# A fused transformer block: the calls behind step 50 of its attention in another order, and the squares of the last FFN all on ScalarE

**Profile.** The page is one execution under the profiler, slowest core; times in us unless marked ns, Lnnn a source line. Parts: engine busy times, 40 slices in busy tenths (PEclk is TensorE's granted clock), DMA queues, the critical chain, the costliest instruction groups (busy, mean ns, idle before and its releaser), DMA issues.

```text
span 845.9 us, 19016 instructions
## 1 busy us (share of the span) xinstructions
PE 705.9 (83%) x5912; PEld 518.1 (61%) x5980; DVE 755.6 (89%) x1782; ACT 699.6 (83%) x2207; POOL 530.5 (63%) x954
## 2 busy tenths in 40 slices
PE   2774796886616799999999999999998878889997
PEld 2333474555303577777777777777776656656665
DVE  4799888998886999999999999999999799997654
ACT  2563798999985999999999999999998877765542
POOL 4713452455308999889899898898976557456200
PEclk9986898998959999999999999999999999999999
DMA  9512000002090264535355446354543525630001
GB/s 246 187 50 100 1 1 1 2 1 100 16 183 11 53 99 85 93 73 97 76 91 86 81 87 94 75 91 82 89 76 62 95 47 110 107 69 26 1 26 51
DMA packets 175684, 61.74 MB, mean 73 GB/s; under 512 B 155616, under 2 KB 173280, under 8 KB 175328
## 3 DMA queue, kind: packets, MB, share of 16 engines
q1 hardware_dynamic: 172656, 57.78, 34.1%
q10 hardware_dynamic: 2928, 2.75, 1.2%
HBM read 16.46 MB, written 2.10 MB: 22 GB/s over the span
## 4 chain that ended last, share of the span: by engine, by line
DVE 38%; PE 12%; ACT 10%; issue 6%; POOL 3%; DMA 0%; POOLq 0%; DVEq 0%; SPq 0%; ACTq 0%
DVE c_parts L2845 8%; DVE c_smax L2827 8%; DVE c_rs L2794 4%; PE c_p_s L2084 4%; ACT c_p_s L2296 3%; DVE err L222 3%; DVE vf_lo L2863 3%; DVE c_rc L2789 3%; DVE c_qT_lo L2818 3%; PE c_p_y L2100 2%; PE c_p_o L2100 2%; ACT c_parts L2309 2%; ACT c_junk L2271 2%; DVE off L187 1%; PE c_p_q L1950 1%
## 5 line engine op out<-in xcount | busy, mean ns | idle before, releaser
L2296 ACT ACTIVATE c_p_s<-c_p_s,c_nbias,c_qrms 128x192 f32<-128x192 f32 (+1 forms) x256 | 166.9, 768 | 12.8 <-POOL c_nbias L2618 12.7
L2309 ACT ACTIVATE c_parts<-c_p_s,c_rinv 128x192 bf16<-128x192 f32 (+1 forms) x256 | 131.6, 690 | 4.6 <-DVE c_rinv L2836 4.3
L2845 DVE SCALAR_TENSOR_TENSOR c_parts<-c_p_s,c_rinv,c_parts 128x192 bf16<-128x192 f32 (+1 forms) x256 | 110.8, 477 | 4.0 <-ACT c_parts L2309 3.9
L2296 ACT ACTIVATION_READ_ACCUMULATOR c_p_s<-c_p_s,c_nbias,c_qrms 128x1 f32 x256 | 107.0, 435 | 0.0
L1998 PE MATMUL c_p_s<-c_kT,c_qT_hi 128*128 128x128 bf16 (+1 forms) x512 | 102.0, 250 | 0.0
L2827 DVE TENSOR_REDUCE c_smax<-c_p_s 128x1 f32<-128x192 f32 (+1 forms) x256 | 95.4, 416 | 2.3 <-PE c_p_s L1998 2.1
L2271 ACT ACTIVATE c_junk<-c_p_q 128x128 bf16<-128x128 f32 x256 | 81.5, 502 | 10.6 <-PE c_p_q L1950 10.6
L2553 POOL TENSOR_TENSOR c_rot<-c_rc,c_rs 128x512 f32<-128x512 f32 x64 | 82.0, 1282 | 6.2 <-DVE c_rs L2794 3.5
L2570 POOL TENSOR_TENSOR c_rms<-c_mean,neghalf 128x5 f32<-128x5 f32 x64 | 75.6, 1181 | 0.7
L2271 ACT ACTIVATION_READ_ACCUMULATOR c_junk<-c_p_q 128x1 f32 x256 | 74.3, 433 | 0.0
L2045 PE MATMUL c_p_y<-wo_hi,vf_hi 128*128 128x256 bf16 x256 | 69.8, 273 | 3.9 <-DVE vf_lo L2863 3.0
(11 more groups left out here) (260 smaller groups left out, 2832.2 us busy)
## 6 DMA issues: line engine op xcount, KB each, us to landing
X<-in_x ACTq DMA_DIRECT2D x4, 512.0 KB, 11.4
vc<-in_wq SPq DMA_DIRECT2D x1, 2048.0 KB, 7.5
vc<-in_wo SPq DMA_DIRECT2D x1, 2048.0 KB, 7.9
vc<-a_zero SPq DMA_DIRECT2D x2, 1024.0 KB, 9.2
c_pT<-c_parts SPq DMA_TRANSPOSE x128, 3.3
out<-X SPq DMA_DIRECT2D x8, 256.0 KB, 2.5
vc<-in_up SPq DMA_DIRECT2D x2, 512.0 KB, 8.8
vc<-in_down SPq DMA_DIRECT2D x2, 512.0 KB, 12.6
```

What stands on the lines that cost most here:

```text
L2296: last = nc.scalar.activation(s, s, ACT.Exp, bias=nbias[:, n % 4, t:t + 1], scale=qrms[:, 2 * j + i, t:t + 1], accum_out=rsum[:, n % 4, t: ...
L2309: last = nc.scalar.activation(parts[:, j % 2, i, at], p_s[n % 3][:, at], ACT.Copy, scale=rinv[:, n % 4, t:t + 1])
L2845: last = nc.vector.scalar_tensor_tensor(parts[:, j % 2, i, ALL + OFF[t]:ALL + OFF[t] + ROW[t]], p_s[n % 3][:, at], rinv[:, n % 4, t:t + 1] ...
```

**Old kernel.**

| what | value |
|---|---|
| time, median of 3 runs | 849.64 us (847.38 to 850.88) |
| the profiled execution's own time | 848.03 us |
| its span on the core | 845.9 us |
| busy over the span | PE 83%, DVE 89%, ACT 83%, POOL 63% |
| chain that ended last, by engine | DVE 38%, PE 12%, ACT 10%, issue 6%, POOL 3% |

**Task.**

```python
x = x + _L0_xattn_ref(_layernorm(x), ctx_2048, mask)
x = x + _L0_ffn_ref(_layernorm(x), up_kernel, up_bias, down_kernel, down_bias)
x = x + _L1_xattn_ref(_layernorm(x), ctx_2048, wq, wk, wv, wo, wk_ctx, wv_ctx, q_norm_w, k_norm_w)
x = x + _L1_ffn_ref(_layernorm(x), w_fc, w_proj)

# _L1_xattn_ref: 16 query heads, 4 key heads, head size 128, 64 context keys
q, k = rope(rms_norm(q)), rope(rms_norm(k))
scores = einsum('blhd,bmhd->bhlm', q, k_full) * scale + mask
out = einsum('bhlm,bmhd->blhd', softmax(scores), v_full).reshape(B, L, -1) @ wo

# _L1_ffn_ref
for s in SHRINKS:                     # 16 of them, for each block of 64
    deq = clip(round(wb / (base * s)), -15, 15) * base * s
    err = sum((deq - wb) ** 2); keep the s with the least err
h = maximum(x @ deq(w_fc).T, 0.0)     # 256 -> 1024
return (h * h) @ deq(w_proj).T        # 1024 -> 256
```

**Patch.** Three things are changed. The written-out lists of all engines behind step 50 have their calls in another order. All 24 squares of FFN groups 1 to 3 leave DVE's list and go to ACT's as `g_square`, so that ACT does 32 of them. In `LateSearch` the table that gives a trial its buffer of `off` is another one from trial 53 on, and the numbering of the totals follows the new calls; the loops up to step 50 issue the same calls in the same order. Of the lists only the parts around the start of the FFN are shown.

```diff
@@ -138,7 +138,7 @@
 
 
 
-    LAST, RINGS = 52, 55
+    LAST, RINGS, LATER = 52, 55, 2
 
     def __init__(self, nc, sb, sem, name, first, ahead):
         super().__init__(nc, sb, sem, name, first)
@@ -151,13 +151,13 @@
             if not late:
                 self.made_at[n] = made + 1
             self.near_of[n] = n % 4 if n >= self.RINGS else 2 + n // 2 % 2 if late else made % 2
-            self.off_of[n] = n % 3 if n >= self.RINGS else 1 + n // 2 % 2 if late else 0
+            self.off_of[n] = (0, 2, 1)[n % 3] if n > self.LAST else 1 + n // 2 % 2 if late else 0
             for table, before in ((self.near_of, self.near_before), (self.off_of, self.off_before)):
                 before[n] = max((m for m in range(n) if table[m] == table[n]), default=None)
         self.total_at = {}
         for s in range(-ahead, units):
-            for n in (s + ahead - 1, s + ahead - 3):
-                if 0 <= n < units and self.is_late(n) == (n == s + ahead - 3):
+            for n, late in ((s + ahead - self.LATER, True), (s + ahead, False)):
+                if 0 <= n < units and self.is_late(n) == late:
                     self.total_at[n] = len(self.total_at) + 1
 
     def is_late(self, n):
@@ -1923,7 +1923,7 @@
         STEPS = NP * NB
...
         STEPS = NP * NB
         FIRST, CUT = -8, 50
         EARLY, LOADED = 8, STEPS - 4
-        find = LateSearch(nc, sb, sem, "c", NB, EARLY)
+        find = LateSearch(nc, sb, sem, "c", 8, EARLY)
 
         def within(op):
 
@@ -2111,144 +2111,144 @@
                 project_q(s + 8)
                 score(s + 4, 1)
             project_kv(57)
+            turn_q(56)
             finish(49)
+            project_q(58)
             finish(50)
-            project_q(58)
             score(54, 0)
+            values(51)
+            project_kv(58)
+            project_q(59)
             score(54, 1)
-            values(51)
...
+            score(63, 0)
+            score(63, 1)
             w_turn(1)
-            score(62, 1)
-            score(63, 0)
+            z_turn(1, 0)
             values(61)
-            w_turn(2)
-            score(63, 1)
-            finish(60)
             up(0, 0)
-            up(0, 1)
             finish(61)
             values(62)
+            w_turn(2)
+            up(0, 1)
+            finish(62)
+            values(63)
             w_turn(3)
+            z_turn(1, 1)
             up(0, 2)
+            finish(63)
             up(0, 3)
-            values(63)
-            finish(62)
             w_turn(4)
-            finish(63)
+            down(0, 0)
+            down(0, 1)
+            down(0, 2)
+            up(0, 4)
+            down(0, 3)
             w_turn(5)
-            up(0, 4)
-            down(0, 0)
-            w_turn(6)
             up(0, 5)
-            down(0, 1)
             up(0, 6)
             up(0, 7)
-            w_turn(7)
-            down(0, 2)
-            down(0, 3)
-            down(0, 4)
-            z_turn(1, 0)
-            down(0, 5)
-            down(0, 6)
-            z_turn(1, 1)
-            down(0, 7)
             up(1, 0)
             up(1, 1)
-            z_turn(2, 0)
+            w_turn(6)
             up(1, 2)
             up(1, 3)
-            z_turn(2, 1)
             up(1, 4)
+            w_turn(7)
             up(1, 5)
             up(1, 6)
+            down(0, 4)
+            down(0, 5)
+            z_turn(2, 0)
+            down(0, 6)
+            down(0, 7)
+            z_turn(2, 1)
+            up(1, 7)
             down(1, 0)
-            z_turn(3, 0)
             down(1, 1)
             down(1, 2)
             down(1, 3)
             down(1, 4)
             down(1, 5)
-            up(1, 7)
-            up(2, 0)
-            up(2, 1)
...
-            up(2, 3)
-            up(2, 4)
-            up(2, 5)
-            up(2, 6)
             down(1, 6)
             down(1, 7)
+            up(2, 0)
+            z_turn(3, 0)
+            up(2, 1)
+            up(2, 2)
+            down(2, 0)
+            z_turn(3, 1)
+            up(2, 3)
+            down(2, 1)
+            up(2, 4)
+            down(2, 2)
+            down(2, 3)
+            up(2, 5)
+            down(2, 4)
+            up(2, 6)
             up(2, 7)
+            down(2, 5)
             up(3, 0)
             up(3, 1)
+            down(2, 6)
             up(3, 2)
-            down(2, 0)
-            down(2, 1)
...
             g_high(0, 5)
             rectify(0, 6)
+            g_square(0, 6)
+            g_high(0, 6)
             rectify(0, 7)
-            g_square(0, 6)
-            w_high(7)
-            g_high(0, 6)
+            rectify(1, 0)
             g_square(0, 7)
             g_high(0, 7)
-            z_high(1, 0)
-            z_high(1, 1)
-            rectify(1, 0)
             rectify(1, 1)
+            w_high(6)
+            g_square(1, 0)
+            rectify(1, 2)
+            g_square(1, 1)
+            rectify(1, 3)
+            w_high(7)
+            g_high(1, 0)
+            g_high(1, 1)
             z_high(2, 0)
-            g_high(1, 0)
-            rectify(1, 2)
+            g_square(1, 2)
+            g_high(1, 2)
+            rectify(1, 4)
+            g_square(1, 3)
             z_high(2, 1)
-            rectify(1, 3)
-            g_high(1, 1)
-            rectify(1, 4)
-            g_high(1, 2)
+            g_high(1, 3)
...
+            rectify(3, 5)
             g_high(3, 3)
-            rectify(3, 5)
             rectify(3, 6)
+            g_square(3, 5)
             rectify(3, 7)
             g_high(3, 4)
             g_high(3, 5)
+            g_square(3, 6)
+            g_square(3, 7)
             g_high(3, 6)
             g_high(3, 7)
 
@@ -2619,16 +2644,15 @@
                                         ).then_inc(bias_done, 1)
 
             @within
-            def find_shrink(n):
-                find.late_shrink(pool, n // find.UNITS, n % find.UNITS)
-
-            @within
             def find_late(n):
-                find.late_distance(pool, n // find.UNITS, n % find.UNITS)
+                if find.is_late(n):
+                    find.late_shrink(pool, n // find.UNITS, n % find.UNITS)
+                    find.late_distance(pool, n // find.UNITS, n % find.UNITS)
 
             @within
             def find_late_square(n):
-                find.late_square(pool, n // find.UNITS, n % find.UNITS)
+                if find.is_late(n):
+                    find.late_square(pool, n // find.UNITS, n % find.UNITS)
 
             def deviation(i):
                 pool.wait_ge(norm_stat, 2 * i + 2)
@@ -2658,11 +2682,8 @@
                 roots(s + 5)
                 biases(s + 2, 0)
                 rotate_q(s + 5)
-                if find.is_late(s - 3 + EARLY):
...
+                if n < find.UNITS * (NSHRINK - find.first) and not find.is_late(n):
+                    find.total(dve, n // find.UNITS, n % find.UNITS)
+
+            @within
+            def find_late_total(n):
+                if find.is_late(n):
+                    find.total(dve, n // find.UNITS, n % find.UNITS)
 
             trials = [P, NSHRINK, NBLK]
             cand = flat(sb["off"], None)[:, 0:NSHRINK * NBLK].rearrange("p (i k) -> p i k", i=NSHRINK)
 
             def choose_least():
-                dve.wait_ge(find.summed, STEPS)
+                dve.wait_ge(find.summed, find.UNITS * (NSHRINK - find.first))
                 nc.vector.tensor_reduce(sb["best"][:], sb["err"][:].rearrange("p i k -> p k i"), AX, ALU.min
                                         ).then_inc(chosen, 1)
...
@@ -2961,12 +2989,6 @@
                 nc.vector.tensor_tensor(zT_lo[:, i % 2, h, :], p_t, zT_hi[:, i % 2, h, :], ALU.subtract
                                         ).then_inc(z_lo, 1)
 
-            def square(i, k):
-                n = FK * i + k
-                dve.wait_ge(rect_done, n + 1)
-                part(dve, g_lo, n - 1)
-                nc.vector.tensor_tensor(sq[:, n % 2], rect[:, n % 2], rect[:, n % 2], ALU.mult).then_inc(sq_done, 1)
-
             def g_rest(i, k):
                 n = FK * i + k
                 dve.wait_ge(g_hi, n + 1)
@@ -2988,238 +3010,211 @@
                 maxima(s + 4, 0)
...
+            rests(62, 0)
             w_low(0)
-            rests(61, 1)
-            maxima(62, 0)
+            z_low(0, 1)
+            maxima(63, 0)
+            inverses(62, 1)
+            maxima(63, 1)
             deq_unit(2)
+            rests(62, 1)
             deq_round(2)
             deq_scale(2)
-            maxima(62, 1)
-            maxima(63, 0)
-            inverses(62, 0)
-            values(60)
-            z_low(0, 1)
-            rests(62, 0)
+            inverses(63, 0)
+            inverses(63, 1)
+            w_low(1)
+            values(61)
+            rests(63, 0)
+            rests(63, 1)
             deq_unit(3)
             deq_round(3)
-            inverses(62, 1)
             deq_scale(3)
-            inverses(63, 0)
-            rests(62, 1)
-            rests(63, 0)
-            maxima(63, 1)
```

(313 more changed lines are left out.)

287 lines of the change are left out of this document (116 added, 171 removed).

**Predicted.** DVE was taken to limit from 640 to 760 us, then PE to 841 us, so only PE's 22.4 us of idle time could shrink. Sum: 849.6 - 5 - 2 + 1 = 843.6 us, range 837 to 850.5 us.

**Outcome.** Run time went down by 1.2%.

| | before | after |
|---|---|---|
| time, median | 850.06 us | 839.88 us (837.86 to 841.07) |
| ratio, 95% interval | | 0.988 (0.9857 to 0.9903) |
| profiled execution, its own time | 848.03 us | 837.86 us |
| its span | 845.9 us | 835.8 us |

The account below looks back on a forecast made before the run.

Parts of the forecast that it names:

- what limits: 640 to 760 us: DVE (VectorE) limits, busy 110.7 of 120 us; 760 to 841 us: PE (TensorE), busy 80.3 of 81 us.
- VectorE's idle time: Before 760 us: the new order may win a little of DVE's 9.3 us of idle time, say 2 us.
- the work moved behind the last values: End of attention: about two and a half weight pieces and a w_low move behind, less z_low and g_rest; 5 us.
- moving the squares is what makes the room: FFN: squares gain nothing directly; 17.0 us off DVE lets weight passes move behind the attention's last values.
- 1 us for stalls in the FFN: FFN: ups up to seven units ahead of downs wait for ACT and DVE through small buffer rings; 1 us lost.
- The two main terms: Saturated stretch brought forward by about 5 us, and 2 us of DVE's idle time before 760 us won.

**Why the prediction was right, and which of its terms were not.**

The time fell from 850.1 to 839.9 us, where 843.6 us was forecast, in a range of 837 to 850.5 us. The main cause: the attention ends 10 us earlier on VectorE, the limit there, and the FFN behind it takes as long as before. VectorE wrote the last attention values at 755.2 us before and at 745.2 us after, and from there to the end of the span it is 90.7 and 90.6 us. Of the 10 us, 6.7 are idle time of VectorE that is gone (9.3 to 2.6 us between 640 us and the last values), and 3.3 are less work ahead of the last values.

All kernels reach `values(49)`, the last values inside the loops, by the same lists, at 643.3 to 646.9 us. From the end of its write to the end of the last values' write the profiled executions took, in us:

| kernel | length | VectorE busy | VectorE idle |
|---|---|---|---|
| before | 111.9 | 102.6 | 9.3 |
| before, one bias on GpSimd moved | 108.1 | 102.5 | 5.6 |
| new order up to 700 us, then the old | 107.0 | 102.6 | 4.4 |
| old order up to 700 us, then the new | 109.9 | 100.9 | 9.0 |
| after | 101.6 | 99.1 | 2.6 |
| after, the 24 squares back on VectorE | 101.6 | 99.0 | 2.5 |
| after, old order from FFN group 1 on | 104.4 | 99.1 | 5.3 |
| after, eight weight passes ahead of `values(62)` | 114.8 | 106.9 | 7.9 |

The new order up to 700 us takes idle time away and leaves the work as it is. The work falls only with the new order from there. (Counted from `values(49)` the work falls by 3.6 us, counted from 640 us by 3.3, as the kernel after reaches 640 us a little further back in its lists.)

- **Right: what limits.** The forecast said that VectorE limits up to about 760 us and TensorE from there, and that only the time ahead of the saturated stretch can be won. Seven of the eight kernels confirm it, all but the one with the squares put back in the new order: between 90.6 and 90.8 us from the start of the last values' write to the end of the span, whatever came ahead. With the squares put back it was 99.4 us.
- **Mis-sized: VectorE's idle time.** The forecast gave 2 us to it; it measured 6.7 us. It counted on a fifth of the 9.3 us without a look at the single waits, although the trace of before showed one that was a matter of order alone: ScalarE waited 4.7 us for a 0.2 us bias on GpSimd, which stood behind a call that waits for VectorE. Moving that single call in the old kernel brought 846.7 us against 849.3. The new order up to 700 us with the old one behind it brought 845.6 us.
- **Mis-sized: the work moved behind the last values.** The forecast said 5 us, and it is 3.3 us. Two scaling passes, two rounds, three first passes of weight pieces and a w_low went behind, but ahead of the last values came not only a z_low and a g_rest but also the statistics of group 1, a call of 1.8 us that the sum did not have (by the usual times 5.8 us went and 3.2 us came, 2.6 us less; the other 0.7 us is of the size by which single passes differ between the two traces, such as a rounding pass ahead of the last values that took 1.38 us before and 0.43 us after). The other way round, with eight weight passes put ahead of the last but one values, the last values came 13.3 us later and the kernel took 851.5 us. This shows the direction and not a price of one for one: by the usual times only 3.8 us more work stood ahead of the last values, but VectorE was busy 7.8 us more, as some passes took longer beside GpSimd, and idle 5.3 us more, as it waited for a TensorE that had stood still and then ran at the 1.2 GHz level.
- **Wrong: that moving the squares is what makes the room.** The forecast said that a lighter VectorE in the FFN lets weight passes go behind the attention. VectorE had that room anyway: with 20 of the 24 squares left there, in the old order of the FFN, and the new order ahead of it, the kernel took 840.4 us, the same within its interval. What the squares' place can cost is order, not load: put back on VectorE inside the new order, where a down follows its up closely, they cost 7.9 us (847.7 us), with the attention as short (101.6 us in the table) and VectorE idle more than a third of the FFN, because a square that waits for its own up holds back the g_rest that the next down needs.
- **Not needed: 1 us for stalls in the FFN.** TensorE was busy 71.00 of 71 us from 760 us on.

The two main terms missed in opposite directions (4.7 us too little, 1.7 us too much), and the stalls were 1 us too much, so the forecast gain of 6 us missed the measured 10 by 4 us and the time stayed in the range. That it did is in part luck: the largest part of the gain came from a term set at 2 us, and the step that the forecast built on, the squares, had no part in it.

What stays open: by the medians the new order up to 700 us alone is worth 3.7 us, the new order from there alone 1.3 us, both together 9 to 10; by the table it is 4.9 and 2.0 of 10.3 us. Behind the old head the new tail saves 1.7 us of work in place of 3.6 and almost no idle time. That it needs the state the new head leaves is read from VectorE's idle time between 700 us and the last values (2.35 us behind the old head, 0.55 us behind the new one), and was not tested by itself. The other buffer table of the late trials is in every kernel that begins with the new order and in none that begins with the old one; its share was not tested either.

**What to carry to other kernels.**

Where each engine runs a fixed list, look in the timeline for a tiny instruction that is ready and comes late: what stands ahead of it on its own list, and what does that wait for? On the limiting engine, put work that nobody needs soon behind the last link of the stage, and count everything that trades places with it. Whether a pass may go to another engine is decided by which calls it stands ahead of there, and only then by that engine's busy share.

**What the runs showed of the hardware.**

A pass of VectorE over 128x512 float32 with one input (the rounding, `mag<-mag`) takes 0.43 us when GpSimd is idle and 1.37 us when a two-input pass of GpSimd is running. GpSimd in the kernel with the weight passes put ahead, beside VectorE's rows at 745.29 and 746.70 us above:

```profile
744.74 1.64 POOL L2676 TENSOR_TENSOR off<-mag,xT_hi 128x512 f32<-128x512 f32 x1 [1.55 <-DVE mag L2961]
746.46 1.32 POOL L2679 TENSOR_TENSOR err<-xT_hi,off 128x512 f32<-128x512 f32 x1
748.87 1.64 POOL L2676 TENSOR_TENSOR off<-mag,xT_hi 128x512 f32<-128x512 f32 x1 [1.09 <-DVE mag L2961]
```

The first GpSimd pass ends at 746.38 us and VectorE's at 746.66 us; the second at 747.78 and VectorE's at 748.07. VectorE's pass ends 0.28 to 0.29 us behind GpSimd's each time. Four of the six rounding passes of pieces 4 to 6 took 1.37 us in that kernel; in the kernel after all twelve of pieces 0 to 5 took 0.41 to 0.43 us, since GpSimd was waiting while they ran, and one of piece 6, begun while GpSimd ran, took 1.38 us.

All these long passes have one length, so they alone do not tell a pass that stands still from one that is slower. A one-input pass over 128x1024 does: it took 1.40 us in the kernel with the old order up to 700 us and the new one behind it (first pair below), 0.83 us in the kernel with the new order up to 700 us and the old one behind it (second pair), and 0.67 to 0.69 us in the kernels before and after.

```profile
706.84 1.27 POOL L2577 TENSOR_TENSOR c_rot<-c_rc,c_rs 128x512 f32<-128x512 f32 x1
707.26 1.40 DVE L2913 TENSOR_SCALAR off<-off 128x1024 f32<-128x1024 f32 x1
...
699.44 1.45 POOL L2588 TENSOR_TENSOR c_rot<-c_rc,c_rs 128x128 f32<-128x128 f32 x1
700.60 0.83 DVE L2893 TENSOR_SCALAR off<-off 128x1024 f32<-128x1024 f32 x1
```

It began 0.85 us ahead of the end of GpSimd's pass in the first and 0.29 us ahead in the second, and both times it ended 0.55 us behind it. Its length follows the end of GpSimd's pass, so it stood still for most of that time. The Trainium skill (page "SBUF — State Buffer", section "SBUF: two separate sides") says that VectorE, in its two-port modes or with two inputs from SBUF against a GpSimd instruction that reads SBUF, and GpSimd share a pair of ports as an exclusive lock, which the one that starts first holds for its whole instruction; the trace agrees. So the order also sets the length of these passes, and putting weight passes next to each other cost 4 x 0.94 = 3.8 us that no sum of their usual times has.

A second one: two executions of the same lists can differ by several microseconds. The kernel with the old order from group 1 on has the lists of the kernel after up to 778 us, and its profiled execution wrote the last values 6.2 us later (751.3 against 745.2 us), with times from 837.6 to 844.1 us over four executions. Of this, 2.3 us was there at `values(1)` (305.9 against 303.6 us), 1.0 us more at `values(49)` (646.9 against 643.6 us), and 2.8 us came behind that. The first long wait there is ScalarE's for the DMA transpose of the probabilities:

```profile
661.11 0.84 ACT L2309 ACTIVATE c_parts<-c_p_s,c_rinv 128x192 bf16<-128x192 f32 x2 [2.45 <-DMA c_pT<-c_parts]
```

In the kernel after the same wait was 0.65 us. So a milestone is best timed from one that both kernels reach by the same lists, and what a single profile shows of 1 or 2 us is not to be trusted without the times of further executions.
